# Self-attention of a decoder kernel: single steps against pairs of steps

## The edit

The 16 steps of each of four groups become one loop of 32 pairs of steps (an even and an odd one) and a closing iteration. In an iteration TensorE does the transposes of the pair before, two halves, a value projection and the router's pieces, then the scores of both steps of the pair to come, then the values of both steps of the pair before. The scores of a pair use banks 0 to 2, with no other set. ScalarE makes all copies of transposed probabilities (three of 128 x 512 in a pair) and the scaling ahead of the router, of which VectorE made one copy in two steps and the scaling before. VectorE no longer copies a group's input. The 36 scatters go to other steps. The core of the diff, in the order tables, GpSimd, ScalarE, VectorE, TensorE:

```diff
+        PAIRS = SU * NG // 2
+        PPG = SU // 2
+        FINISH = ("turn", "logits", "gates", "b2")
+        EARLY_PIECE = {3: "turn", 5: "rank", 7: "pick"}
+        NEXT_PIECE = {5: "base"}
+        MID_PIECE = {3: "logits", 6: "gates", 7: "b2"}
+        TAIL_AT = {0: "tokens0", 1: "tokens1", 2: "context", 3: "out", 6: "rms"}
...
-        SCATTER_AT = {(2, 10): 2, (2, 11): 1, (2, 12): 2, (2, 13): 1, (2, 14): 2, (2, 15): 1, (2, 16): 2, (2, 17): 2,
...
+        SCATTER_AT = {22: 3, 23: 3, 24: 3, 25: 3, 26: 3, 27: 2, 28: 3, 29: 4, 30: 6, 31: 6}
...
+            def normalised_probs(u):
+                w = 128 * (u % 2 + 1)
+                pool.wait_ge(c_ri, u + 1)
+                p4 = Pc[:, u % 4, :, :, 0:w].rearrange("p r m k -> p (r m) k")
+                pool.tensor_tensor(p4, p4, rinv[:, u % 4, 0:4].unsqueeze(2).to_broadcast([128, 4, w]), ALU.mult).then_inc(c_pn, 1)
+
+            def pair_step(G):
+                g, n = divmod(G, PPG)
...
+                if G < PAIRS:
+                    normalised_probs(2 * G)
...
+                for i in scatters(G):
+                    scatter(i)
+                if G < PAIRS:
+                    normalised_probs(2 * G + 1)
+                for step in halves_of(G)[1:]:
+                    pool.wait_ge(s_xu, spare_count(step) + 1)
+                    rotate(step[1] // 4, step[1] // 2 % 2)
...
+            def pair_step(G):
+                g, n = divmod(G, PPG)
+                if G < PAIRS:
+                    exps(2 * G, (0, 1))
+                if G >= 1:
+                    act.wait_ge(c_t, 3 * (G - 1) + 1)
+                    if G >= 2:
+                        act.wait_ge(c_pv, G - 1)
+                    act.activation(PTc[:, 0, 0, :], bank[4], ACT.Copy).then_inc(c_pt[0], 1)
+                if G >= 2:
+                    keep(G - 2)
...
+                if G < PAIRS:
+                    exps(2 * G + 1, (1, 0))
+                if G >= 1:
+                    for i, r in enumerate((0, 1)):
+                        act.wait_ge(c_t, 3 * (G - 1) + 2 + i)
+                        act.activation(PTc[:, 1, r, :], bank[5 - r], ACT.Copy).then_inc(c_pt[1 - r], 1)
+                for fg in scale_step(G):
+                    scaled(fg)
...
-                        nc.vector.tensor_copy(PTc[:, v % 2, 0, :], bank[4]).then_inc(c_pt[0], 1)
...
+            def self_scores(G):
+
+                hq, k0 = G % PPG // 2, G % 2 * S
+                if G % 2 == 0:
                     for i in range(2):
-                        pe.wait_ge(s_qr[i], 128 * (HQ * g + hq + 1))
-                heads = [score_bank(u + SU * g, r)[:, 0:2 * w].rearrange("p (m k) -> p m k", m=2) for r in range(2)]
-                for r in range(2):
-                    if 2 * (SU * g + u) + r >= 3:
-                        pe.wait_ge(c_nm, 2 * (SU * g + u) + r - 2)
-                for mm in range(2):
-                    for r in range(2):
-                        rows = slice(64 * r, 64 * r + 64)
-                        last = nc.tensor.matmul(heads[r][:, mm, :], QR[rows, hq % 2, mm, q * 128:(q + 1) * 128],
-                                                KR[rows, hq % 2, mm, k0:k0 + w],
-                                                start=True, stop=True, skip_group_check=True)
-                        if mm:
-                            last.then_inc(c_s, 1)
+                        pe.wait_ge(s_qr[i], 128 * (G // 2 + 1))
+                if G:
+                    pe.wait_ge(c_nm, 4 * G)
+
+                def tile(o, r, mm):
+                    rows = slice(64 * r, 64 * r + 64)
+                    w, q = 128 * (o + 1), 2 * (G % 2) + o
+                    dst = bank[1 + r][:, mm * w:(mm + 1) * w] if o else bank[0][:, (2 * r + mm) * w:(2 * r + mm + 1) * w]
+                    return nc.tensor.matmul(dst, QR[rows, hq % 2, mm, q * 128:(q + 1) * 128], KR[rows, hq % 2, mm, k0:k0 + w],
+                                            start=True, stop=True, skip_group_check=True)
+
+                tile(0, 0, 0)
+                tile(1, 1, 0)
+                tile(0, 0, 1).then_inc(c_s, 1)
+                tile(1, 0, 0)
+                tile(1, 1, 1)
+                tile(1, 0, 1)
+                pe.wait_ge(c_s, 2 * G + 1)
+                tile(0, 1, 0)
+                tile(0, 1, 1).then_inc(c_s, 1)
...
+            def turn_even(G):
+                pe.wait_ge(c_pn, 2 * G + 1)
+                if G:
+                    pe.wait_ge(c_pt[0], 2 * G)
+                for r in range(2):
                     for mm in range(2):
-                        for kt in range(nk):
+                        c = (2 * r + mm) * 128
+                        last = nc.tensor.transpose(bank[4][:, c:c + 128], Pc[:, 2 * G % 4, r, mm, 0:128], ident[:, :])
+                last.then_inc(c_t, 1)
+
+            def turn_odd(G, r):
+                pe.wait_ge(c_pn, 2 * G + 2)
+                if r == 0 and G:
+                    pe.wait_ge(c_pt[1], G)
+                if r == 1:
+                    pe.wait_ge(c_pt[0], 2 * G + 1)
+                for mm in range(2):
+                    for kt in range(2):
+                        c = (2 * mm + kt) * 128
+                        last = nc.tensor.transpose(bank[5 - r][:, c:c + 128], Pc[:, (2 * G + 1) % 4, r, mm, kt * 128:(kt + 1) * 128],
+                                                   ident[:, :])
+                last.then_inc(c_t, 1)
...
+            def pair_step(G):
+                if G >= 1:
+                    turn_even(G - 1)
+                for step in early_pieces(G):
+                    fill_spare(step)
+                halves = halves_of(G)
+                for step in halves[:1]:
+                    fill_spare(step)
...
+                if G >= 1:
+                    turn_odd(G - 1, 0)
+                    turn_odd(G - 1, 1)
+                for step in next_pieces(G) + v_fill(G):
+                    fill_spare(step)
+                for step in halves[1:]:
+                    fill_spare(step)
+                for step in mid_pieces(G):
+                    fill_spare(step)
+                if G + 1 < PAIRS:
+                    self_scores(G + 1)
+                if G >= 1:
+                    pair_values(G - 1)
```

More of the change, by code:

```diff
@@ new lines, in program, with piece_of @@
+        PPG = SU // 2
[4 more added lines that the diff above has]
+        TAIL_AT = {0: "tokens0", 1: "tokens1", 2: "context", 3: "out", 6: "rms"}
+        def piece_of(table, G):
+            g, n = divmod(G, PPG)
+            if not 1 <= g < NG or n not in table:
+                return []
+            piece, fg = table[n], g - 1
+            if piece == "pick" and fg != NG - 2 or piece in ("rank", "base") and fg == 0:
+                return []
+            return [(piece, fg)]
@@ new lines, in early_pieces, with next_pieces, mid_pieces, late_pieces @@
+        def early_pieces(G):
+            return piece_of(EARLY_PIECE, G)
+        def next_pieces(G):
+            return piece_of(NEXT_PIECE, G)
+        def mid_pieces(G):
+            g, n = divmod(G, PPG)
+            tail = [("tail", TAIL_AT[n], B - 1)] if g == 0 and n in TAIL_AT else []
+            outs = [("out", 1, g - 1)] if 1 <= g < NG and n == 1 else []
+            return tail + outs + piece_of(MID_PIECE, G)
+        def late_pieces(G):
+            g, n = divmod(G, PPG)
+            outs = [("out", 0, g - 1)] if g >= 1 and n == 0 else []
+            return outs + ([("out", 1, NG - 1)] if G == PAIRS else [])
@@ L485, in program, with v_fill, halves_of, scale_step @@
+        def v_fill(G):
+            return [("v", (G + 1) // 2, (G + 1) % 2)] if 0 < G < PAIRS - 1 else []
+        def halves_of(G):
+            return [("half", i) for i in (2 * G + AHEAD, 2 * G + AHEAD + 1) if i < SU * NG]
+        def scale_step(G):
+            g, n = divmod(G, PPG)
+            return [g - 1] if 1 <= g < NG and n == 2 else []
         OWN = {1: "squares", 2: "root", 3: "scale", 4: "turn", 5: "logits", 7: "router", 9: "choose", 11: "gates", 12: "b2"}
@@ L517, in program, with scatters @@
         GATHERED = [(m_sc, 16 * 3 * ST)] + [(g_y[i], 0) for i in range(8)]
-        def scatters(g, u):
-            done = sum(n for at, n in SCATTER_AT.items() if at < (g, u))
-            return range(done, done + SCATTER_AT.get((g, u), 0))
+        def scatters(G):
+            done = sum(n for at, n in SCATTER_AT.items() if at < G)
+            return range(done, done + SCATTER_AT.get(G, 0))
         def expert_numbers_of(engine, first, count):
@@ L533, in slot_batch @@
             return STEPS[k][1] if k < len(STEPS) and STEPS[k][0] == "slots" else None
[L535 to L553, removed]
@@ L556, in spare_steps_of @@
[L556 to L568, removed]
@@ L570, in spare_place @@
[L570 to L575, removed]
-        SPARE_BASE = len(SPARE_FIRST)
-        PICKED = spare_count(NG - 1, ("pick", 2)) + 1
-        SPARE_ALL = spare_before(NG)
-        SECOND_ALL = spare_before(NG, True)
```

(209 more changed lines are left out.)

250 lines of the change are left out of this document (61 added, 189 removed).

## The computation

```python
q = _rope((xn @ q_w + q_b).reshape(b, s, H, HD).transpose(0, 2, 1, 3), theta)   # k likewise
scores = jnp.einsum('bhqd,bhkd->bhqk', q, k) * scale
scores = jnp.where(causal, scores, -jnp.inf)
attn = jax.nn.softmax(scores, axis=-1)
ctx = jnp.einsum('bhqk,bhkd->bhqd', attn, v)
attn_out = ctx.transpose(0, 2, 1, 3).reshape(b, s, H * HD) @ o_w + o_b + xn
an = _rmsnorm(attn_out, gamma2)
logits = an @ router_w + router_b          # the experts follow
```

## The kernel as it stood

| | before |
|---|---|
| time, median of 3 runs | 864.23 us (862.95 to 864.55) |
| profiled execution: its own time, its span | 865.54 us, 863.8 us |
| busy TensorE matmul, weight load | 793.0 us (92%), 524.6 us (61%) |
| busy VectorE, ScalarE, GpSimd | 691.5 us (80%), 575.6 us (67%), 558.8 us (65%) |
| chain that ended last, by engine | TensorE 53%, GpSimd 19%, VectorE 14%, issue 8%, ScalarE 5% |
| values of the self-attention (L2462), first and last start | 451.3 us, 744.1 us |
| busy TensorE in the stretch from 560 to 620 us | 59.25 of 60.00 us |

### One profiled run, no edit

How to read it: one execution, slowest core, us unless ns; L and a number is a source line. 1 busy time by engine, 2 the same in 40 slices (tenths; PEclk the granted TensorE clock), 3 DMA queues, 4 the chain that set the end, 5 groups by cost and what they waited for, 6 DMA issues and landing times.

```text
span 863.8 us, 17397 instructions
## 1 busy us (share of the span) xinstructions
PE 793.0 (92%) x5325; PEld 524.6 (61%) x5325; DVE 691.5 (80%) x2498; ACT 575.6 (67%) x1449; POOL 558.8 (65%) x630
## 2 busy tenths in 40 slices
PE   5799999999879999999889999999999888989995
PEld 2344444444456767766546676667667556889774
DVE  3788888889788988889878859985995895475688
ACT  3588788776489999999656646655654556354345
POOL 4888888888663333333367749675788888564663
PEclk9899999999999999999999999999999999999998
DMA  8300000000005111100222222221223127264212
GB/s 243 117 2 0 1 1 0 1 0 1 0 28 141 40 53 57 39 1 2 50 60 67 71 50 51 59 64 47 57 75 85 51 74 222 87 183 139 69 41 71
DMA packets 57851, 51.88 MB, mean 60 GB/s; under 512 B 11586, under 2 KB 43042, under 8 KB 57762
## 3 DMA queue, kind: packets, MB, share of 16 engines
q1 hardware_dynamic: 55394, 46.05, 19.3%
q0 software_dynamic: 2304, 4.72, 1.9%
q10 hardware_dynamic: 64, 0.02, 0.0%
HBM read 21.66 MB, written 12.32 MB: 39 GB/s over the span
## 4 chain that ended last, share of the span: by engine, by line
PE 53%; POOL 19%; DVE 14%; issue 8%; ACT 5%; ACTq 0%; DVEq 0%; POOLq 0%
PE psum L2094 5%; PE psum L2265 5%; DVE area L1518 4%; PE psum L2127 4%; POOL area L989 4%; PE psum L2111 4%; PE psum L2402 3%; PE psum L2422 3%; PE psum L2462 3%; PE psum L2324 3%; PE psum L2153 3%; POOL area L898 3%; PE psum L2440 3%; POOL slot_in L977 2%; PE psum L1978 2%
## 5 line engine op out<-in xcount | busy, mean ns | idle before, releaser
L989 POOL TENSOR_TENSOR area<-area,rinv 128x512 f32<-128x512 f32 x64 | 94.1, 1472 | 64.7 <-DVE rinv L1839 64.3
L1298 ACT ACTIVATE area<-area,negmax 128x128 f32<-128x128 f32 (+1 forms) x256 | 112.8, 444 | 18.6 <-DVE negmax L1518 18.3
L1145 ACT ACTIVATE area<-area,negmax 128x256 f32<-128x256 f32 x256 | 108.8, 505 | 0.3
L1518 DVE CUSTOM_DVE_ANT_0 area<-psum,area 128x256 f32<-128x256 f32 x256 | 93.2, 420 | 18.3 <-PE psum L2079 17.5
L1506 DVE SCALAR_TENSOR_TENSOR area<-psum,ccol,cs 128x512 f32<-128x512 f32 x128 | 89.5, 740 | 22.1 <-PE psum L2127 21.9
L1518 DVE CUSTOM_DVE_ANT_0 area<-psum,maskc 128x128 f32<-128x128 f32 (+1 forms) x256 | 75.8, 352 | 9.3 <-PE psum L2153 9.3
L2127 PE MATMUL psum<-area,qkw 128*128 128x512 f32 x128 | 72.5, 649 | 7.4 <-DVE area L1506 4.7
L2094 PE MATMUL psum<-ident,area 128*128 128x128 f32 x512 | 70.6, 278 | 9.1 <-DVE area L1558 7.6
L2094 PEld LDWEIGHTS psum<-ident,area 128*128 128x128 f32 x512 | 56.6, 142 | 18.5 <-issue 11.1
L1288 ACT ACTIVATE area<-psum 128x512 f32<-128x512 f32 x32 | 19.1, 598 | 71.9 <-PE psum L2462 71.8
L2440 PEld LDWEIGHTS psum<-ident,area 128*128 128x128 f32 x384 | 44.9, 142 | 35.5 <-issue 25.5
(11 more groups left out here) (315 smaller groups left out, 2081.3 us busy)
## 6 DMA issues: line engine op xcount, KB each, us to landing
area<-area SPq DMA_DIRECT2D x256, 64.0 KB
slot_out<-area SPq DMA_DIRECT2D x17, 256.0 KB, 2.4
area<-slot_in SPq DMA_DIRECT2D x8, 512.0 KB, 4.1
slot_in<-gate SPq DMA_DIRECT2D x5, 768.0 KB, 4.6
area<-in_L_ffn_re_w SPq DMA_DIRECT2D x14, 256.0 KB, 3.6
area<-in_mask_BxSxS_ik SPq DMA_DIRECT2D x8, 256.0 KB, 4.0
area<-in_L_attn_W SPq DMA_DIRECT2D x5, 256.0 KB, 6.1
area<-in_x SPq DMA_DIRECT2D x4, 256.0 KB, 3.5
```

The lines of the kernel that those rows point to most:

```text
L989: pool.tensor_tensor(p4, p4, rinv[:, u % 4, 0:4].unsqueeze(2).to_broadcast([128, 4, w]), ALU.mult)\
L1145: last = act.activation(P[:, n % 4, r, mm, :], P[:, n % 4, r, mm, :], ACT.Exp, bias=negmax[:, n % 4, r, mm:mm + 1], scale=-1.0)
L1298: last = act.activation(Pc[:, u % 4, r, mm, 0:w], Pc[:, u % 4, r, mm, 0:w], ACT.Exp, bias=negmax[:, u % 4, r, mm:mm + 1], scale=-1.0, accu ...
L1518: return nc.vector.tensor_tensor_reduce(out=dst, in0=scores, in1=mask, scale=1.0, scalar=HIGHEST, op0=ALU.add, op1=ALU.min, accum_out=low)
```

## Timing with the edit

The kernel now needs 1.4% more time.

The changed kernel takes 875.28 us in the median of 7 runs (874.24 to 879.39), against 864.40 us for the kernel before (8 runs, 862.91 to 865.55): 1.0141 times as long, with a 95% interval of 1.0118 to 1.0165. The profiled execution took 880.86 us with a span of 879.1 us, 5.6 us above the median, so differences of a few us between two profiles are not to be read closely.

A forecast was written before the change was run, and what follows sets the result against it. TensorE was taken to set the pace, GpSimd in ten late pairs. Saved tile-shape moves (20 to 26 us), some 5 us of vanished waits, less some for shared score banks: 864 less 26 is 838 us, 820 to 858 in 8 of 10 cases.

The forecast's parts named there:

- TensorE saves moves between tile shapes: Per pair of steps, four of about seven tile-shape moves vanish at 0.16 to 0.20 us each: 20 to 26 us over 32 pairs.
- I add some 5 us for waits that vanish: Extra gain of some 5 us put on top of the saved tile-shape moves, for waits expected to disappear.
- The single set of score banks: Both steps of a pair now share one set of score banks; some gain, no size given, was taken off for it.
- neither engine is named by these rows as the one that ends the chain: ScalarE takes the probability copy and scaling from VectorE; the rows name neither engine as ending the chain; no size given.
- the chain runs almost wholly through TensorE: In the stretch the change touches, TensorE sets the pace first and the chain of waits runs almost wholly through it.
- GpSimd's 8.4 to 8.6 us for a pair with three scatters: In the last two token groups, normalisations, rotation and scatters make GpSimd set the step, limiting the gain of ten pairs.
- The prediction's case for a slower kernel: Each of 32 pairs waits in series on maxima, exponentials and three copies, losing its 0.8 us and 0.3 more: 874 us.

## Review

### Why the prediction was wrong

The forecast was 838 us, faster; the kernel takes 875.28 us, slower by 10.9 us. The main cause: TensorE waits in the pairs that carry more than attention, on VectorE where the choice of experts runs ahead of the maxima and on GpSimd where scatters run ahead of the odd step's probabilities. With only these two moved further back in their engines' queues the kernel took 865.28 us, 10.0 us less.

**Right: TensorE saves moves between tile shapes.** The forecast was 0.6 to 0.8 us for each pair of steps, from seven such moves down to three at 0.16 to 0.20 us. The trace bears it out: plain pairs, which carry no router piece, output projection or tail of the cross-attention, fell from 7.82 us (15.64 us for two, from 558.95 to 574.59 us) to 7.06 us, by 0.76 us, and the three moves that remain cost 0.16, 0.23 and 0.18 us (transposes 0.59 against 0.43 for their columns, scores 1.51 and values 1.46 against 1.28). The page "TensorEngine Tiling (Array Packing)" of the Trainium skill says under "Key Properties" that changing the tiling mode drains TensorE; the trace agrees, with these three numbers.

**Failed: "I add some 5 us for waits that vanish".** Waits were added, and this is the main cause of the result. The prediction multiplied a plain pair's gain by 32 and took the upper end, but many pairs also carry pieces of the router or scatters. Before, VectorE took a step's scores two steps ahead, did one router piece in a step, and did the choice of experts behind the step's maxima. After, both steps' maxima of the next pair are taken in one go, at the end of the iteration, and the choice stood ahead of them. In the first of three such places VectorE worked on it for 5.9 us, ScalarE waited for the maxima, TensorE stood for 5.94 us at the transposes, and then the value projection and a half projection ran at half rate (1.71 us for 0.86 us of work; the granted clock was 0.50, the lower of the two levels of 1.2 and 2.4 GHz). The interval was 15.61 us instead of 7.06, and 18.01 us in the next group, where TensorE also stood before the ranking of tokens that needs the choice. Moving only the choice behind the maxima brought 15.61 to 11.12 us and the kernel to 871.75 us. With the ranking one pair later and the scatters moved as well it took 860.65 us, faster than before the change. The single set of score banks, for which the prediction took off an unnamed amount, shows no wait in the plain pairs: they are TensorE's own work from end to end.

**Failed: "neither engine is named by these rows as the one that ends the chain".** That dismissed VectorE on a few rows of the kernel before, where it held 14% of the whole chain. The claim that the chain runs almost wholly through TensorE rested on 40 us; from 447 to 745 us its largest single piece was GpSimd's normalisation, 11.8%. In the changed kernel VectorE is on the chain at all three of these choices of experts. With the choice behind the maxima TensorE still stood 3.30 us for VectorE in the first of them, and the interval stayed 4.1 us above a plain one. Cutting the choice into two pairs left the sum of the two intervals where it was (18.75 against 18.68 us), and the kernel took 865.16 us against 860.65 with the choice whole, as the ranking then waited for the later masks in the other two groups. So the runs point to VectorE's length in these pairs as a cost of its own, besides its place; no run made the choice shorter.

**Mis-sized: GpSimd's 8.4 to 8.6 us for a pair with three scatters.** That GpSimd holds up these pairs was right, but this was a sum of busy times, with 1.0 us for a scatter and three scatters in a pair. From one scatter to the next it is 1.26 us, and GpSimd's own iteration with three of them took 9.1 us (651.08 to 660.16 us). The ten intervals from pair 21 to pair 31, with all they carry, took 111.8 us (622.05 to 733.84), 97.7 us before (624.84 to 722.57). The change puts four to six scatters into each of the last three iterations, and all between the two normalisations. Six of them hold up the odd step's probabilities by 7.6 us. TensorE waited 12.7 us for GpSimd at the odd transposes; with the scatters at the end of the iteration it waited 2.9 us, the ten intervals took 103.9 us, and the kernel took 870.25 us.

**The prediction's case for a slower kernel had nearly the right time (874 us), by luck: its mechanism was wrong.** It had each pair wait in series on maxima, exponentials and ScalarE's three copies. Plain pairs show no such wait. They were TensorE's own work from end to end, and stayed at 7.06 us when ScalarE was given a fourth copy of 0.59 us.

With the choice behind the maxima and the scatters last, the kernel took 865.28 us: together they account for 10.0 of the 10.9 us of slowdown. They leave 27 us to the forecast of 838 us, and the best variant (860.65 us) leaves 23 us; where these went stays open. One part the traces locate: the first token group has neither a choice nor scatters, and yet it gained nothing. From its first scores to those of pair 8 it took 61.9 us before, 63.3 us in the changed kernel and 62.4 us in the best variant; its first pair alone took 9.5 us in the best variant, from its scores to the next, where it had taken 6.0 us. No run tested why. Other candidates in the best variant's trace are the router's length on VectorE and a granted clock of 0.89 from 680 to 740 us.

### What to carry to other kernels

This pipeline, made tighter, gained in its plain iterations and gave it back in those that carry something else; so price the odd iterations one by one, not the plain one times their number. Where two steps' worth of lookahead became one pair, the 5.9 us of work that stood ahead of the pair's first dependent operation came into the loop whole, and its interval grew by 8.6 us. Place side work behind that operation, and see whose in-order queue waits for its result next.

### What the runs showed of the hardware

Some of VectorE's operations between tiles in SBUF stretch while GpSimd runs a tensor operation (the search for the indices just ahead of them does not: 0.18 us each in both kernels). The cast of 128 x 32 indices and the one-hot masks of 128 x 124 (duration in ns: min, median, max), in the kernel before:

```profile
L1764 DVE CAST area<-area x4: 181/520/527, 548.6 to 774.5; 128x32 f32<-128x32 uint32 x4
...
L1767 DVE TENSOR_TENSOR area<-expf,area x12: 279/282/290, 549.1 to 775.1; 128x124 f32<-128x124 f32 x12
```

and in the changed kernel:

```profile
L1759 DVE CAST area<-area x4: 181/1348/2561, 549.2 to 789.8; 128x32 f32<-128x32 uint32 x4
...
L1762 DVE TENSOR_TENSOR area<-expf,area x12: 273/284/1341, 550.6 to 790.4; 128x124 f32<-128x124 f32 x12
```

The cast that took 1.35 us began at 549.21 us and ended at 550.55; GpSimd's normalisation of 1.89 us had begun at 548.62 and ended at 550.52. Two of the three masks behind it took 1.29 and 1.34 us and ended 0.14 us behind the two operations of GpSimd's rotation. Before, the masks fell into GpSimd's gaps (0.68 us for the three), but three of the four casts did not: the first began during such an operation, took 0.52 us and ended 0.04 us behind it. The shortest cast took 0.18 us. So of the 5.9 us of the choice about 2.9 us are collision that the kernel before did not have (1.35 and 2.75 us against 0.52 and 0.68 us), and 3.2 us against the shortest; busy time counts them as VectorE's work. With the choice behind the maxima the cast took 0.35 us and the masks 1.69 us, so a collision of 1.2 us was left. No run isolates its price in the kernel's time. The page "SBUF — State Buffer" of the Trainium skill says under "SBUF: two separate sides" that VectorE and GpSimd share a pair of ports under an exclusive lock: a GpSimd operation, or a VectorE operation of the kinds named there (with two inputs in SBUF, for one), that starts first gets the pair for the whole instruction while the other blocks; the end of the cast 0.04 us behind GpSimd's agrees.
